# A cross-attention stack on one Trainium2 core: where a layer norm stands among VectorE's softmax steps, and the order of TensorE's products after the last unit

## The chip, the cores and the metric

The kernel runs on one core of one Trainium2 chip. The metric is device time in microseconds of one execution, as the median of several. The engines of the core work side by side, each through its own queue in order, and wait for one another through semaphores: TensorE (PE, matrix products, results in PSUM), VectorE (DVE), ScalarE (ACT), GpSimd (POOL) and SyncE (SP, which issues the DMAs).

## The reference

Four layers follow one another on x (32 batches, 64 tokens, 256 channels) with a context of the same shape: a recurrent layer, an audio-like attention, a small channel attention, and a last layer of two cross attentions and an MLP. The change touches the last one, cut here to what is computed (16 heads of 128; the MLP is 1024 wide; a bias row is added to keys and values as a 65th position):

```python
def _cross_attention(q_in, kv_in, wq, bq, wk, bk, wv, bv, wo, bo, bias_k, bias_v):
    qh = (q_in @ wq + bq).reshape(b, q_len, H, K)
    kh = concatenate([(kv_in @ wk + bk).reshape(b, t, H, K), bias_k])
    vh = concatenate([(kv_in @ wv + bv).reshape(b, t, H, K), bias_v])
    logits = jnp.einsum('bqhk,bthk->bhqt', qh, kh) / sqrt(K)
    ctx = jnp.einsum('bhqt,bthk->bqhk', softmax(logits), vh).reshape(b, q_len, H * K)
    return ctx @ wo + bo

h = _layer_norm(x, ln1_scale, ln1_offset)
x = x + _cross_attention(h, xf_1, ...)
h = _layer_norm(x, ln2_scale, ln2_offset)
x = x + _cross_attention(h, xf_2, ...)
h = _layer_norm(x, ln_mlp_scale, ln_mlp_offset)
return x + (gelu(h @ w_fc1 + b_fc1, approximate=False) @ w_fc2 + b_fc2)
```

## The kernel before

The function attention_mlp holds the last layer; it takes the stretch from about 563 us to the end. The 2048 tokens are cut into 4 groups of 512 (g), the 16 heads into 8 pairs. One unit is one group under one pair of heads; pairs are taken two at a time, so a loop step i has 8 units (j: first pair with groups 0 to 3, second pair with groups 0 to 3), an attention has 4 steps and 32 units, and the layer 64 units. Products of 32-bit numbers are made in three passes over numbers split in two parts (a_hi, a_lo): hi with hi, hi with lo, lo with hi. All orders are written out by hand, engine by engine; the Python loops are unrolled, and nothing is rearranged later.

In a unit j TensorE makes queries(0), keys(0), queries(1), sometimes the transposes of the next layer norm (norm, line 1405), keys(1), project_out of unit j-2 (line 1438, 24 products of 256 columns), the transposes of the probs of unit j-1 (line 1412), the two halves of the values, the scores of unit j (line 1506) and the context of unit j-1 (heads_out, line 1423). All products by three passes except project_out are made on line 1397, those of the MLP's first matrix (fc1) too; fc2 is line 1545.

ScalarE brings queries and keys from PSUM (qT, line 1613; k3T, line 1620), applies the layer norm's scale and offset (affine, line 1590), copies pT, takes square roots for a layer norm (deviation, line 1584), brings the context (c_hi, line 1602) and applies Exp to the scores (line 1641). Exp and the square root need different tables, and ScalarE loads a table when it changes over.

VectorE adds the projected output to the residual stream (add_out, line 1719), takes a layer norm's statistics (stats, lines 1678 and 1681), adds the bias to the values (line 1736), splits the transposed layer norm into two parts (split, lines 1698 and 1700), normalises a group for a layer norm (normalise: a reciprocal on line 1686 and four instructions on line 1691, result xn), takes the maximum of the scores (line 1748) and subtracts it (line 1750, result e, semaphore less_made), makes the remainder c_lo of the context of unit j-1 (ctx_lo_part, line 1710), and after ScalarE's Exp the sum (line 1755), its reciprocal and the probs (line 1759).

A layer norm's groups are normalised only in some units: groups 2 and 3 of the first norm in the first two units of attention 0; groups 0 and 1 of the second norm in the last two units of attention 0, groups 2 and 3 in the first two of attention 1; groups 0 and 1 of the MLP's norm in the last two of attention 1. These are 8 units of 64. The xn of group g is transposed by TensorE in the following unit (norm), scaled by ScalarE, split by VectorE, and then used by queries or, in the MLP, by fc1.

After the last unit, called LAST (the one before it is BEFORE), TensorE goes through an order written out by hand that mixes the last outputs with the first MLP products: project_out(BEFORE), fc1(0), the transposes of the probs of LAST, norm(2,1), fc1(1), heads_out(LAST), fc2(0), project_out(LAST), fc1(2), fc2(1), and so on. VectorE's row there is add_out(BEFORE), stats, the split of gelu(0) (split_gelu, lines 1770 and 1772), c_lo of LAST, split(2,1), normalise(2,2), the split of gelu(1), add_out(LAST), and so on. GpSimd turns raw weights into their two parts (lines 1369 to 1375), one pair at a time.

Of the kernel before, what the change touches and what calls it, by code (L numbers as in the profile page):

```python
# [1232 lines left out]
def attention_mlp(nc, whole, alloc, sem, ps, k):  # L1233
# [3 lines left out]
    with ExitStack() as stack:  # L1237
# [46 lines left out]
        def tiles(g):  # L1284
            return slice(g * GJ, (g + 1) * GJ)
# [5 lines left out]
        def parts(j):  # L1291

            return j % UNITS // GROUPS, j % GROUPS

        def upto(t, g):

            return t * GROUPS + g + 1

        def unit(att, i, j):

            return i * UNITS + (att * ALL + j + 1)

        def head(att, i, j, hd):

            return i * 2 * UNITS + (att * 2 * ALL + 2 * j + hd + 1)
# [6 lines left out]
        def passes(a_hi, a_lo, b_hi, b_lo):  # L1312

            return ((a_hi, b_hi), (a_hi, b_lo), (a_lo, b_hi))
# [14 lines left out]
        BEFORE = (1, ITER - 1, UNITS - 2)  # L1329
# [62 lines left out]
        def _(pe):  # L1392
# [15 lines left out]
            def turn_probs(att, i, j, bank):  # L1408

                pe.wait_ge(s["probs_made"], unit(att, i, j))  # L1410
                for n in range(2 * C):
                    last = pe.transpose(ps[:, bank, n * P:(n + 1) * P], probs[:, 2 * n:2 * n + 2, :], eye[:])  # L1412
                last.then_inc(s["probs_turned"], 1)
# [14 lines left out]
            def project_out(att, i, j, first=False):  # L1428
                pp, g = parts(j)
                pe.wait_ge(s["ctx_lo_made"], unit(att, i, j))  # L1430
                if not first:
                    pe.wait_ge(s["out_added"], unit(att, i, j - 1))
                for t in range(GJ):
                    at = (t % 2 * 2 + t // 2) * P
                    for hd in HEADS:
                        for n, (a, b) in enumerate(passes(c_hi, c_lo, w_hi, w_lo)):

                            last = pe.matmul(ps[:, BO + t // 2, (t % 2) * E:(t % 2 + 1) * E], a[:, hd, at:at + P],  # L1438
                                             b[:, pp, WO + hd * E:WO + (hd + 1) * E], start=hd == 0 and n == 0 and t % 2 == 0,
                                             stop=hd == 1 and n == 2, skip_group_check=True)  # L1440
                last.then_inc(s["out_made"], 1)
# [84 lines left out]
            def fc1(m):  # L1526
                g, f = m // FT, m % FT
                if f == 0:
                    pe.wait_ge(s["split_made"], upto(2, g))
                if m >= 2:  # L1530
                    pe.wait_ge(s["gelu_made"], m - 1)
                terms = [(lambda c, a=a: a[:, c, f * P:(f + 1) * P], lambda c, b=b: b[:, c, g * GT:(g + 1) * GT])
                         for a, b in passes(f1_hi, f1_lo, h_hi, h_lo)]
                products(ps[:, m % 2, :], terms, C).then_inc(s["fc1_made"], 1)

            def fc2(m):
                g, f = m // FT, m % FT
                bank = 2 + g % 2 * 2
                pe.wait_ge(s["gelu_split"], m + 1)
                if f == 0 and g >= 2:  # L1540
                    pe.wait_ge(s["fc2_added"], g - 1)
                for t in range(GJ):
                    three = passes(g_hi, g_lo, f2_hi, f2_lo)
                    for o, (a, b) in enumerate(three):
                        last = pe.matmul(ps[:, bank + t // 2, (t % 2) * E:(t % 2 + 1) * E], a[:, m % 2, t * P:(t + 1) * P],  # L1545
                                         b[:, f, :], start=f == 0 and o == 0 and t % 2 == 0, stop=f == FT - 1 and o == 2,
                                         skip_group_check=True)
                last.then_inc(s["fc2_made"], 1)

            project_out(*BEFORE)  # L1550
            pe.wait_ge(s["v_read"], head(*LAST, 1))
            pe.wait_ge(s["f_ready"], 1)
            fc1(0)
            turn_probs(*LAST, BB)
            pe.wait_ge(s["less_made"], unit(*LAST))
            norm(2, 1)
# [2 lines left out]
            heads_out(*LAST)  # L1559
            pe.wait_ge(s["hT_made"], upto(2, 1))  # L1560
            fc2(0)
            project_out(*LAST)
            fc1(2)
            fc2(1)
            norm(2, 2, BC)
            fc1(3)
# [107 lines left out]
        def _(ve):  # L1674
# [9 lines left out]
            def normalise(t, g):  # L1684
                ve.wait_ge(s["sd_made"], upto(t, g))
                ve.reciprocal(rs[:, tiles(g)], sd[:, tiles(g)])
                ve.drain()
                if t == 2 and g == 0:
                    ve.wait_ge(s["f_ready"], 1)
                for j in range(g * GJ, (g + 1) * GJ):  # L1690
                    last = ve.tensor_scalar(xn[:, j, :], xres[:, j, :], mv[:, j, 0:1], rs[:, j:j + 1], ALU.subtract, ALU.mult)  # L1691
                last.then_inc(s["xn_made"], 1)
# [13 lines left out]
            def ctx_lo_part(att, i, j):  # L1706
                pp, g = parts(j)
                ve.wait_ge(s["ctx_hi_made"], head(att, i, j, 1))
                for hd in HEADS:
                    last = ve.scalar_tensor_tensor(c_lo[:, hd].rearrange("p (a x) -> p a x", a=2),  # L1710
                                                   ps[:, BC:BC + 2, hd * GT // 2:(hd + 1) * GT // 2], hb[:, pp, 3, hd:hd + 1],
                                                   c_hi[:, hd].bitcast(F32).rearrange("p (a x) -> p a x", a=2),
                                                   ALU.add, ALU.subtract)
                last.then_inc(s["ctx_lo_made"], 1)
# [7 lines left out]
            def attention(att):  # L1722
                def units(i, peeled, last):
                    for j in range(UNITS):
                        pp, g = parts(j)
                        first = peeled and att == 0 and j == 0
                        if not (peeled and att == 0 and j < 2):
                            add_out(att, i, j - 2)
                        due = stats_of(att, j, peeled, last)
                        if due:  # L1730
                            stats(*due)
                        if g == 0:
                            ve.wait_ge(s["w_ready"], i * 2 + (att * PAIRS + pp + 1))
                        for half in range(2):
                            ve.wait_ge(s["v_made"], head(att, i, j, half))
                            ve.tensor_tensor(v[:, g % 2, 2 * half:2 * half + 2],  # L1736
                                             ps[:, (BB, BA)[half], :].rearrange("p (t x) -> p t x", t=2),
                                             vb[:, pp:pp + 1, :].broadcast_to([P, 2, 2 * K3]), ALU.add).then_inc(s["v_read"], 1)
                        turn = norm_of(att, j, peeled, last)
                        if turn:  # L1740
                            split(*turn)
                        if due:
                            normalise(*due)
                        elif peeled and att == 0 and j < 2:
                            normalise(0, j + 2)
                        ve.wait_ge(s["scores_made"], unit(att, i, j))
                        scores = ps[:, BS:BS + 2, :].rearrange("p a (b x) -> p (a b) x", x=SW)[:, :, 0:L + 1]
                        ve.tensor_reduce(r3[:, 0, :], scores, AX, ALU.max)
                        ve.drain()
                        ve.tensor_tensor(e[:], scores, r3[:, 0, :].unsqueeze(2).broadcast_to([P, 2 * GJ, L + 1]), ALU.subtract)\  # L1750
                            .then_inc(s["less_made"], 1)
                        if not first:
                            ctx_lo_part(att, i, j - 1)
                        ve.wait_ge(s["exp_made"], unit(att, i, j))
                        ve.tensor_reduce(r3[:, 1, :], e[:], AX, ALU.add)
                        ve.drain()
                        ve.reciprocal(r3[:, 2, :], r3[:, 1, :])
                        ve.drain()
                        ve.tensor_tensor(probs[:], e[:, :, 0:L], r3[:, 2, :].unsqueeze(2).broadcast_to([P, 2 * GJ, L]), ALU.mult)\
                            .then_inc(s["probs_made"], 1)  # L1760
                        if peeled and pp:
                            add_bias(att, g)

                turns(units)

            def split_gelu(m):
# [117 lines left out]
```

## Time and profile before

| | |
|---|---|
| median of 3 runs | 1618.05 us (1617.86 to 1618.66) |
| the profiled execution | 1617.78 us, span 1616.0 us |
| PE busy | 1510.3 us, 93% of the span |
| DVE busy | 997.7 us, 62% |
| ACT busy | 745.7 us, 46% |
| POOL busy | 385.7 us, 24% |
| mean granted TensorE clock | 0.984 of full speed |

The profiled execution lies 0.27 us below the median. The page's chain of waits, the work that ended last followed back to the start, gives TensorE 59% of the span by its own lines and VectorE 3%; the rest of it lies in many small pieces. Busy shares are means over a layer with few TensorE waits and three earlier layers with many, so what a change is worth is read at the place where it acts. The granted clock in the rows is a share of full speed: 1.00 is 2.4 GHz, 0.50 is 1.2 GHz.

### The profile page before, as it was taken

To read this page: it belongs to the slowest core of one execution; us is meant where nothing else is said; L and a number is where in the kernel's file an instruction comes from. 1 tells how busy PE (TensorE), PEld (TensorE's weight loads), DVE (VectorE), ACT (ScalarE), POOL (GpSimd) and SP (SyncE) were. 2 spreads that over 40 slices of the span, in tenths; PEclk is the share of its full clock that TensorE was granted. 3 is DMA by queue.
4 is the path that set the end of the run, shared out by engine and by line. 5 is a ranking of instruction groups with operands and counts; after the bars stand their busy time and mean duration, and the time that the engine had idled before them with its cause. 6 is when DMAs were issued, how large, how long until landed. Compare 5 with 4: busy or idle time off the path is not lost.

```text
span 1616.0 us, 36339 instructions
## 1 busy us (share of the span) xinstructions
PE 1510.3 (93%) x15633; PEld 1283.8 (79%) x15633; DVE 997.7 (62%) x1702; ACT 745.7 (46%) x1355; POOL 385.7 (24%) x453
## 2 busy tenths in 40 slices
PE   7789999998977789999999999989999999999898
PEld 5466766766755678999999999879999999998797
DVE  4788989998895345555444444665544455455753
ACT  3446677678656433333333333543333333334522
POOL 3643553563441130220221122021022022130000
PEclk9899999999998999999999999999999999999999
DMA  7000000000001010100010000000000020000000
GB/s 195 8 8 15 1 15 15 2 14 8 8 1 50 2 66 2 34 15 20 34 35 1 34 34 30 6 34 2 34 34 34 2 86 34 2 1 2 1 27 27
DMA packets 26241, 39.25 MB, mean 24 GB/s; under 512 B 11777, under 2 KB 20833, under 8 KB 23521
## 3 DMA queue, kind: packets, MB, share of 16 engines
q1 hardware_dynamic: 26080, 36.94, 7.1%
q8 instruction: 123, 2.02, 0.5%
q14 instruction: 38, 0.30, 0.1%
HBM read 34.83 MB, written 2.10 MB: 23 GB/s over the span
## 4 chain that ended last, share of the span: by engine, by line
PE 59%; DVE 3%; ACT 1%; DVEq 1%; issue 0%
PE ps L1397 35%; PE ps L1438 11%; PE ps L1423 4%; PE ps L1506 4%; PE ps L1545 3%; PE ps L1412 2%; PE ps L1518 1%; DVE h_lo L1700 1%; PE ps L1405 1%; DVE xn L1691 1%; DVEq L1699 0%; DVE v L1736 0%; DVE xres L1719 0%; DVE st L1678 0%; DVE e L1750 0%
## 5 line engine op out<-in xcount | busy, mean ns | idle before, releaser
L1719 DVE TENSOR_TENSOR xres<-ps,xres 128x1024 f32<-128x1024 f32 x64 | 78.4, 1225 | 261.9 <-PE ps L1438 261.9
L1602 ACT ACTIVATE c_hi<-ps,hb 128x512 fp32r<-128x512 f32 x128 | 81.1, 685 | 268.2 <-PE ps L1423 268.2
L1369 POOL CAST w_hi<-early 128x512 fp32r<-128x512 f32 x60 | 34.5, 618 | 710.3 <-PE ps L1438 704.4
L1438 PE MATMUL ps<-w_hi,c_hi 128*128 128x256 f32 x512 | 144.5, 282 | 6.3 <-DVE c_lo L1710 6.3
L1397 PE MATMUL ps<-w_hi,ctx_hi 128*128 128x256 f32 x512 | 149.1, 291 | 1.3 <-ACT k3T L1620 1.3
L1736 DVE TENSOR_TENSOR v<-ps,vb 128x512 f32<-128x512 f32 x128 | 87.8, 690 | 94.5 <-PE ps L1397 94.5
L1438 PE MATMUL ps<-w_hi,c_lo 128*128 128x256 f32 x512 | 144.1, 281 | 0.0
L1397 PE MATMUL ps<-w_lo,ctx_hi 128*128 128x256 f32 x512 | 144.0, 281 | 0.0
L1438 PE MATMUL ps<-w_lo,c_hi 128*128 128x256 f32 x512 | 143.9, 281 | 0.0
L1397 PE MATMUL ps<-w_hi,ctx_lo 128*128 128x256 f32 x512 | 143.8, 281 | 0.0
L1208 POOL TENSOR_TENSOR work<-rT,work 128x512 f32<-128x512 f32 x64 | 85.0, 1330 | 168.9 <-DVE work L1030 150.8
L1710 DVE SCALAR_TENSOR_TENSOR c_lo<-ps,hb,c_hi 128x512 fp32r<-128x512 f32 x128 | 90.1, 745 | 53.5 <-ACT c_hi L1602 53.5
L1397 PE MATMUL ps<-h_hi,w_hi 128*128 128x512 f32 x256 | 108.5, 424 | 15.3 <-ACT qT L1613 7.6
L1620 ACT ACTIVATE k3T<-ps,hb 128x512 f32<-128x512 f32 x128 | 88.1, 689 | 54.3 <-PE ps L1397 54.3
L1613 ACT ACTIVATE qT<-ps,hb 128x512 f32<-128x512 f32 x128 | 87.9, 686 | 52.8 <-PE ps L1397 52.8
L1596 ACT COPY pT<-ps 128x512 f32<-128x512 f32 x64 | 37.7, 589 | 158.1 <-PE ps L1412 158.1
L1438 PEld LDWEIGHTS ps<-w_hi,c_hi 128*128 128x128 f32 x512 | 97.2, 190 | 9.5 <-DVE c_lo L1710 6.7
L1397 PE MATMUL ps<-ctx_hi,w_hi 128*128 128x512 f32 x256 | 101.9, 398 | 0.0
L1397 PE MATMUL ps<-h_lo,w_hi 128*128 128x512 f32 x256 | 101.6, 397 | 0.0
L1397 PE MATMUL ps<-ctx_lo,w_hi 128*128 128x512 f32 x256 | 101.6, 397 | 0.0
L1397 PE MATMUL ps<-ctx_hi,w_lo 128*128 128x512 f32 x256 | 101.3, 396 | 0.0
L1397 PE MATMUL ps<-h_hi,w_lo 128*128 128x512 f32 x256 | 101.1, 395 | 0.0
(270 smaller groups left out, 3908.7 us busy)
## 6 DMA issues: line engine op xcount, KB each, us to landing
early<-in_w SPq DMA_DIRECT2D x16, 1024.0 KB, 4.9
early<-in_vrows SPq DMA_DIRECT2D x16, 256.0 KB, 5.2
cin<-in_ctx SPq DMA_DIRECT2D x8, 256.0 KB, 3.2
cinb<-in_ctx SPq DMA_DIRECT2D x8, 256.0 KB, 2.7
xn<-in_fc SPq DMA_DIRECT2D x2, 1024.0 KB, 9.5
out<-xres SPq DMA_DIRECT2D x4, 512.0 KB, 2.9
xres<-in_x SPq DMA_DIRECT2D x1, 1792.0 KB, 9.8
wsq<-in_sq SPq DMA_DIRECT2D x1, 1280.0 KB, 7.4
```

Of the source, the lines that this page charges most:

```text
L1208: gp.tensor_tensor(pr[:, d % Q], rT[:], sc[:, d % 2], ALU.mult).then_inc(GR.sem, GR.one(f"read {d}"))
L1397: last = pe.matmul(out, a, b, start=n == 0, stop=n == len(every) - 1)
L1423: last = pe.matmul(ps[w * L:(w + 1) * L, BC + half, (hd * GJ + n) * L:(hd * GJ + n + 1) * L], v[rows, g % 2, n, at:at + L], pT[rows, hd, n ...
L1438: last = pe.matmul(ps[:, BO + t // 2, (t % 2) * E:(t % 2 + 1) * E], a[:, hd, at:at + P], b[:, pp, WO + hd * E:WO + (hd + 1) * E], start=hd ...
L1506: done = pe.matmul(ps[h * L:(h + 1) * L, BS + hd, t * SW:t * SW + L + 1], qT[:, hd, (2 * t + h) * L:(2 * t + h + 1) * L], kT[:, hd, place, :],
L1545: last = pe.matmul(ps[:, bank + t // 2, (t % 2) * E:(t % 2 + 1) * E], a[:, m % 2, t * P:(t + 1) * P], b[:, f, :], start=f == 0 and o == 0 ...
L1602: act.activation(c_hi[:, hd].rearrange("p (a x) -> p a x", a=2), ps[:, BC:BC + 2, hd * GT // 2:(hd + 1) * GT // 2], ACT.Identity, bias=hb[ ...
L1613: act.activation(qT[:, hd], ps[:, BA, :], ACT.Identity, bias=hb[:, pp, 0, hd:hd + 1])\
L1620: act.activation(kT[:, hd, :, 0:L], ps[:, BB, :].rearrange("p (b l) -> p b l", b=GB), ACT.Identity, bias=hb[:, pp, 1, hd:hd + 1]).then_inc ...
L1710: last = ve.scalar_tensor_tensor(c_lo[:, hd].rearrange("p (a x) -> p a x", a=2), ps[:, BC:BC + 2, hd * GT // 2:(hd + 1) * GT // 2], hb[:, ...
L1719: ve.tensor_tensor(xres[:, tiles(g), :], ps[:, BO:BO + 2, :].rearrange("p a (b x) -> p (a b) x", x=E), xres[:, tiles(g), :], ALU.add).then ...
L1736: ve.tensor_tensor(v[:, g % 2, 2 * half:2 * half + 2], ps[:, (BB, BA)[half], :].rearrange("p (t x) -> p t x", t=2), vb[:, pp:pp + 1, :].br ...
```

## The change

VectorE: within a unit, normalise of the next group moves from ahead of the maximum of the scores to behind c_lo, just ahead of the wait for Exp. This acts in the 8 units that contain a normalise. TensorE: after the last unit fc1(0), with its two waits, moves ahead of project_out(BEFORE), and fc1(2) moves ahead of project_out(LAST). Nothing is added or taken away.

```diff
@@ tensor: after the last unit
-            project_out(*BEFORE)
             pe.wait_ge(s["v_read"], head(*LAST, 1))
             pe.wait_ge(s["f_ready"], 1)
             fc1(0)
+            project_out(*BEFORE)
             turn_probs(*LAST, BB)
...
             fc2(0)
+            fc1(2)
             project_out(*LAST)
-            fc1(2)
             fc2(1)
@@ vector: in every unit
                         if turn:
                             split(*turn)
-                        if due:
-                            normalise(*due)
-                        elif peeled and att == 0 and j < 2:
-                            normalise(0, j + 2)
                         ve.wait_ge(s["scores_made"], unit(att, i, j))
...
                         ve.tensor_reduce(r3[:, 0, :], scores, AX, ALU.max)
...
                         if not first:
                             ctx_lo_part(att, i, j - 1)
+                        if due:
+                            normalise(*due)
+                        elif peeled and att == 0 and j < 2:
+                            normalise(0, j + 2)
                         ve.wait_ge(s["exp_made"], unit(att, i, j))
```

VectorE in the unit LAST, before, from the second half of the split (h_lo) to the probs; r3, rs3, xn3, e3 and probs3 are the tiles r, rs, xn, e and probs of the trace:

```order
L1700 TENSOR_TENSOR h_lo<-xn3,h_hi 128x2x512
L1686 RECIPROCAL rs3<-sd3 128x4 [waits sd_made]
L1691 TENSOR_SCALAR xn3<-xres,xres_mv,rs3 128x256 x4
L1748 TENSOR_REDUCE r3<-ps 128x8 [waits scores_made]
L1750 TENSOR_TENSOR e3<-ps,r3 128x520
L1710 SCALAR_TENSOR_TENSOR c_lo<-ps,hb,c_hi 128x512 [waits ctx_hi_made]
L1755 TENSOR_REDUCE r3<-e3 128x8 [waits exp_made]
L1757 RECIPROCAL r3<-r3 128x8
L1759 TENSOR_TENSOR probs3<-e3,r3 128x512
```

The same stretch of VectorE's row in the changed kernel, whose lines 1744 and 1746 are 1748 and 1750 of before:

```order
L1700 TENSOR_TENSOR h_lo<-xn3,h_hi 128x2x512
L1744 TENSOR_REDUCE r3<-ps 128x8 [waits scores_made]
L1746 TENSOR_TENSOR e3<-ps,r3 128x520
L1710 SCALAR_TENSOR_TENSOR c_lo<-ps,hb,c_hi 128x512 [waits ctx_hi_made]
L1686 RECIPROCAL rs3<-sd3 128x4 [waits sd_made]
L1691 TENSOR_SCALAR xn3<-xres,xres_mv,rs3 128x256 x4
L1755 TENSOR_REDUCE r3<-e3 128x8 [waits exp_made]
L1757 RECIPROCAL r3<-r3 128x8
L1759 TENSOR_TENSOR probs3<-e3,r3 128x512
```

The five instructions of normalise have gone from ahead of the wait for the scores to ahead of the wait for Exp; maximum, subtraction and c_lo now follow the split at once.

TensorE after the last unit's scores, before: the context of BEFORE (line 1423), project_out(BEFORE) (line 1438), fc1(0) (line 1397, first weights f1_hi and f1_lo), the transposes of probs (line 1412); of the 24 and 6 products only the first stand here:

```order
L1423 MATMUL ps<-pT,v3 64x64 x32
L1438 MATMUL ps<-w_hi,c_hi 128x256 [waits out_added,ctx_lo_made]
L1438 MATMUL ps<-w_lo,c_hi 128x256
...
L1397 MATMUL ps<-h_hi,f1_hi 128x512 [waits split_made,f_ready,v_read]
L1397 MATMUL ps<-h_lo,f1_hi 128x512
...
L1412 MATMUL ps<-eye,probs3 128x128 [waits probs_made]
```

The same place in the changed kernel:

```order
L1423 MATMUL ps<-pT,v3 64x64 x32
L1397 MATMUL ps<-h_hi,f1_hi 128x512 [waits split_made,f_ready,v_read]
L1397 MATMUL ps<-h_lo,f1_hi 128x512
...
L1438 MATMUL ps<-w_hi,c_hi 128x256 [waits out_added,ctx_lo_made]
L1438 MATMUL ps<-w_lo,c_hi 128x256
...
L1412 MATMUL ps<-eye,probs3 128x128 [waits probs_made]
```

The six products of fc1(0) and their wait for the split (split_made) have gone ahead of the wait for c_lo (ctx_lo_made).

## Rows read from the trace of the kernel before

**Rows 1.** The page's first line.

```profile
span 1616.0 us, 36339 instructions
```

**Rows 2.** Waits of TensorE: who for whom, us in total, times, longest us.

```profile
PE ps L1397 <- ACT qT L1613: 7.6, 7, 1.4
...
PE ps L1397 <- DVE h_lo L1700: 6.7, 6, 2.4
PE ps L1438 <- DVE c_lo L1710: 6.3, 2, 5.1
```

**Rows 3.** Chain of waits, 1486 to 1512 us: start, us, engine, tile, line, instructions.

```profile
1488.65 1.40 PE ps L1397 x6
1490.05 2.84 PE ps L1438 x24
...
1503.46 5.49 PE ps L1438 x24
1508.95 1.77 PE ps L1397 x6
```

**Rows 4.** Stretches of 1 us: busy by engine, then the granted clock.

```profile
1070.00:1071.00 1.00, 1.00 (x3) 0.81 (x3) 1.00 (x2) 0.00 (x0) 1.00 (x2) 0.50 0.00 0
1503.00:1504.00 1.00, 0.54 (x2) 0.54 (x3) 1.00 (x2) 1.00 (x1) 0.00 (x0) 0.50 0.00 0
```

**Rows 5.** VectorE's timeline in LAST: start, us, line, operation, tiles.

```profile
1497.94 1.22 DVE L1700 TENSOR_TENSOR h_lo<-xn,h_hi 128x1024 fp32r<-128x1024 f32 x1
1499.08 0.17 DVE L1686 RECIPROCAL rs<-sd 128x4 f32<-128x4 f32 x1
1499.33 1.38 DVE L1691 TENSOR_SCALAR xn<-xres,xres_mv,rs 128x256 f32<-128x256 f32 x4
1500.62 0.69 DVE L1748 TENSOR_REDUCE r<-ps 128x8 f32<-128x520 f32 x1
...
1502.01 1.40 DVE L1710 SCALAR_TENSOR_TENSOR c_lo<-ps,hb,c_hi 128x512 fp32r<-128x512 f32 x2
...
1504.36 0.69 DVE L1759 TENSOR_TENSOR probs<-e,r 128x512 f32<-128x512 f32 x1
```

**Rows 6.** TensorE's timeline: the transposes of the probs of LAST.

```profile
1510.56 0.60 PE L1412 MATMUL ps<-eye,probs 128*128 128x128 f32 x4
```

**Rows 7.** TensorE's timeline at the start of three units.

```profile
608.07 0.39 PE L1397 MATMUL ps<-ctx_hi,w_lo 128*128 128x512 f32 x1
609.56 0.50 PE L1397 MATMUL ps<-h_hi,w_hi 128*128 128x512 f32 x1 [1.10 <-ACT qT L1613]
...
611.08 1.04 PE L1405 MATMUL ps<-eye,xn 128*128 128x128 f32 x8
...
1037.44 0.50 PE L1397 MATMUL ps<-h_hi,w_hi 128*128 128x512 f32 x1 [1.09 <-ACT qT L1613]
...
1075.53 0.50 PE L1397 MATMUL ps<-h_hi,w_hi 128*128 128x512 f32 x1 [1.38 <-ACT qT L1613]
```

**Rows 8.** ScalarE's timeline: Exp in two units, brackets hold idle time before it.

```profile
1036.17 0.64 ACT L1641 ACTIVATE e<-e 128x520 f32<-128x520 f32 x1 [1.15 <-DVE e L1750]
...
1484.85 0.64 ACT L1641 ACTIVATE e<-e 128x520 f32<-128x520 f32 x1
```

**Rows 9.** VectorE's timeline: normalise beside GpSimd's conversion.

```profile
1069.81 3.04 DVE L1691 TENSOR_SCALAR xn<-xres,xres_mv,rs 128x256 f32<-128x256 f32 x4
```

**Rows 10.** Line 1748 in the whole trace: shortest, median and longest, in ns.

```profile
L1748 DVE TENSOR_REDUCE r<-ps x64: 687/700/701, 592.1 to 1500.6; 128x8 f32<-128x520 f32 x64
```

**Rows 11.** VectorE's and TensorE's timelines behind heads_out(LAST).

```profile
1516.09 1.41 DVE L1710 SCALAR_TENSOR_TENSOR c_lo<-ps,hb,c_hi 128x512 fp32r<-128x512 f32 x2 [2.85 <-ACT c_hi L1602]
...
1521.36 0.69 DVE L1772 TENSOR_TENSOR ctx_lo<-qT,ctx_hi 128x512 fp32r<-128x512 f32 x1
1521.97 1.22 DVE L1719 TENSOR_TENSOR xres<-ps,xres 128x1024 f32<-128x1024 f32 x1
...
1517.56 0.39 PE L1438 MATMUL ps<-w_hi,c_hi 128*128 128x256 f32 x1 [1.20 <-DVE c_lo L1710]
```

## The prediction, made before the changed kernel ran

> **What bounds the kernel now.** I read the page first: the profiled execution took 1617.78 us, 1616.0 of them the span [rows 1], and TensorE is busy in 93% of that by the page's first table. So a microsecond is won only where TensorE stands still, and the view of who waited for whom, cut to TensorE, was read next [rows 2]. In the part that the change touches three of its lines matter: 5.1 us in one piece for c_lo at line 1438, 7.6 us in seven pieces for qT at line 1397, 6.7 us in six pieces for h_lo at line 1397. The chain of waits and the timelines then say which instruction of VectorE or ScalarE stands behind each.
>
> The long piece is in the last unit. TensorE is idle for 5.1 us before project_out(BEFORE) [rows 2], which starts at 1503.46 [rows 3], and the granted clock falls from 2.4 to 1.2 GHz while it is idle: at 1503 us it is 0.50 [rows 4]. So the stall is paid twice. The 24 products of project_out take 5.49 us there, against 2.84 us one unit earlier [rows 3]. What TensorE waits for is VectorE, which from 1497.94 on works without a gap: split of group 0 (h_lo), normalise(2,1), maximum, subtraction, c_lo, then the sum and probs [rows 5]. normalise(2,1) stands between 1499.08 and 1500.62, that is 1.54 us, ahead of the scores and c_lo, though nothing needs its result before norm(2,1), which stands behind the transposes of probs at 1510.56 [rows 6].
>
> The seven pieces for qT are boundaries between units. Where a unit contains a normalise, its e (scores less maximum) is late by the same 1.54 us, ScalarE's Exp is late, and the next qT stands behind Exp in ScalarE's queue. I call these places A (592 us), B (607), C (1035), D (1053), E (1073); two more, at 1018 and 1484, are the units before C and before the last.
>
> **The change part by part.** No instruction is added or removed, no DMA moves, and the queues of SP and GpSimd are not touched.
>
> *normalise behind scores and c_lo, at A to E.* Maximum, subtraction and Exp come 1.54 us earlier. What this wins is bounded by TensorE itself. At B the last of the products of keys(0) starts at 608.07 [rows 7]; six such products run in 1.40 us [rows 3], 0.23 us apart, so queries(1) could start at 608.30 and starts at 609.56: 1.26 us to win, less than 1.54, so TensorE is the limit. A and D have the same rows to within 0.03 us. Three times 1.26 is 3.8 us. At C Exp waited 1.15 us for e, with ScalarE's table load for it right before that wait [rows 8], so Exp can come at most 1.15 us earlier, and I take the 1.1 us for which TensorE idled [rows 7]. At E normalise ran while GpSimd was converting weights and took 3.04 us instead of 1.38 [rows 5, 9], so e moves by more than TensorE can use; the last product of keys(0) there leaves about 1.5 us (1.38 of idle time as shown [rows 7] and the 0.1 to 0.2 by which a product's modelled end lies behind the next one's start). At 1018 and 1484 nothing is won: Exp starts at 1484.85 with no idle time before it, directly behind its table load [rows 8], so ScalarE, not e, sets it. Sum: 3.8 + 1.1 + 1.5 = 6.4 us. Bounds: the idle times as shown are 1.10 at B (A and D within 0.02), 1.09 and 1.38 [rows 7], together 5.8; the full shift of 1.54 at all five gives 7.7.
>
> What waits behind normalise now? The sum over e and probs; probs are wanted only by the transposes after the next unit's project_out, some 5 us later. And norm of the next group: at B it starts 1.52 us behind queries(1) [rows 7], hence at about 609.8 after the change, while normalise would end at about 609.6 (c_lo stands 1.39 us behind the maximum [rows 5]; the maximum moves to where normalise stood, and normalise takes its 1.54 us behind c_lo). So the cover is thin, 0.2 us at B and D, a little more at C, over 1 us at A, E and before the last unit. If it is gone, every tenth late is a tenth lost.
>
> At E the maximum, the subtraction and c_lo would now run while GpSimd is busy. All 64 maxima took 687 to 701 ns [rows 10], those beside a weight conversion among them, so I let these keep their time. If maximum and subtraction were stretched like normalise, by 3.04/1.38, they would take 1.7 us more, and e would still come 1.4 us earlier, close to the 1.5 that I count.
>
> *normalise behind c_lo in the last unit, and fc1(0) ahead of project_out(BEFORE).* h_lo ends at 1497.94 + 1.22 = 1499.16. fc1(0) needs it and can run from there for 1.40 us (six products of the same shape [rows 3]), to 1500.6. c_lo ends at 1502.01 + 1.40 - 1.54 = 1501.87 [rows 5]. project_out(BEFORE) then runs 1501.92 to 1504.76, at the full clock. VectorE does the same work in another order without a gap, so probs are ready when they were, at 1504.36 + 0.69 = 1505.05, and become what is late next: the transposes of probs start at 1505.09, not at 1510.56 [rows 6]. That is 5.47 us, and I take 5.5. Of these about 2.4 are c_lo and fc1(0) filling the hole, the rest the clock that does not fall.
>
> Everything behind hangs on these transposes: heads_out, c_hi, c_lo of LAST, and VectorE's chain from 1516.09 on. VectorE's work ahead of that c_lo (add_out(BEFORE), stats, the first split of gelu) began when project_out ended, at 1508.95 [rows 3], and can now begin at 1505.05, only 3.9 us earlier. But it ended 2.85 us before c_lo could start [rows 11], and 5.5 - 3.9 = 1.6 of that is enough. So all of it moves by 5.5.
>
> For the clock the trace offers three gaps. It fell in the gap of 5.12 us, and also at E, where TensorE idled 2.4 us for h_lo [rows 2] and ran at 0.50 [rows 4]; it stayed through the gaps of 1.1 to 1.4 us [rows 7, 11]. The change leaves 0.9 us before fc1(0) and 1.2 us between fc1(0) and project_out. Each lies with those that were harmless, so I take no fall, and the gain is the full 5.5; together they come near the harmful one, which is the first rival. [...]
>
> *fc1(2) ahead of project_out(LAST).* TensorE idles 1.20 us before project_out(LAST) for c_lo, and fc1(2), 1.40 us, fits there [rows 11]. But fc2(1) waits for the split of gelu(1), which VectorE starts at 1521.36 at the end of a chain without a gap since c_lo at 1516.09 [rows 11]. That chain does not move, so the 1.2 us of idle time only go to fc2(1). project_out(LAST) ends some 0.2 us later than before against c_lo, but add_out(LAST) stands behind the same VectorE chain (1521.97) about 1.1 us after it, so nothing is lost. Value 0; the ends are a gain of 1.2 and a loss of 0.2.
>
> **Sum.** 1617.78 - 6.4 - 5.5 = 1605.9 for a profiled execution. The median of the runs was 1618.05, 0.27 above it, so 1606.1 us.
>
> **The rivals.**
> 1. The clock falls in the tail all the same. The two short gaps and the short fc1(0) between them form one weak stretch. project_out(BEFORE) would cost 5.49 instead of 2.84 [rows 3], and the time is 1606.1 + 2.7 = 1608.8. For it: the 2.4 us gap at E was enough. Against it: fc1(0) stands in the middle, and gaps as short as either of the two left the clock at full.
> 2. Only the tail pays. norm waits at A to E for what queries(1) no longer waits for, since normalise now ends just ahead of it: 1606.1 + 6.4 = 1612.5. Against it are the 0.2 us and more worked out above.
> 3. Only A to E pay. The tail holds another wait that I read wrongly (probs, or pT on ScalarE): 1606.1 + 5.5 = 1611.6. Against it: VectorE's and ScalarE's rows there show that c_lo alone held project_out.
> 4. Slower. normalise, last in VectorE's row, makes norm late, TensorE stands still behind it in order, and the clock falls. A wait of 2.4 us, as the one at E [rows 2], and after it products at half clock, 2.65 us more as for project_out [rows 3], are 5.05 us; at B, C and D that is 15.2 against a gain of 11.9, so 1606.1 + 15.2 = 1621.3. It decides once normalise ends some 1.5 us later at each of the three than its rows say. The trace has one such case, 1.66 us at E beside GpSimd [rows 5, 9], and GpSimd is busy at E alone.
>
> **How the numbers follow.** The forecast has a chance of 0.76, rival 1 0.12, rival 2 0.05, rival 3 0.03, rival 4 0.02; 0.02 is for no change at all. The range goes down to 1604.2 (the full shift at A to E and something of fc1(2)) and up to 1609.4 (the clock in the tail, and a few tenths late at B and D). About 0.2% or 3.2 us is what can be told from no change. Faster is the forecast with rivals 1 to 3, 0.96, of which I keep 0.02 back for a reading that fails in both halves: faster 0.94, same 0.03, slower 0.03.
>
> **What would show it.** In the profile after: queries(1) at A, B, D and E without a wait for qT, at 1018 and 1484 with the wait that they have now; norm without a wait for xn at B and D; fc1(0) starting right behind h_lo and before c_lo; project_out(BEFORE) in about 2.8 us and a granted clock of 1.00 there; the transposes of probs waiting for VectorE; fc2(1) waiting about 1.3 us for the split of gelu(1). The prediction is wrong if project_out(BEFORE) takes over 4 us, if TensorE waits for xn, or if the transposes of probs still start more than 8 us behind h_lo.

## The result, and the profile after

The changed kernel took 1609.65 us in the median of 6 runs (1605.51 to 1610.68) against 1618.16 us for the kernel before (1616.51 to 1619.28, 6 runs): a ratio of 0.9942, 95% interval 0.9929 to 0.9956. Two later sets of six runs gave 0.9917 (0.9898 to 0.9935) and 0.9918 (0.9893 to 0.9943). The change is faster by 0.6 to 0.8%. The prediction was 1606.1 us with a range of 1604.2 to 1609.4: the direction and, by the ratio (0.9942 x 1618.05 = 1608.7), the range hold, but the median of the runs lies 0.25 us above the range. By the two later ratios it would be 1604.6 and 1604.8 us. The kernel before spread as well: in the later sets it ran from 1615.87 to 1628.33 us. The profiled execution took 1605.51 us, where 1605.9 was worked out for one.

The whole time turned out to be a coarse scale for this change, because the layers before the last one vary from run to run. A better one is the last layer alone, from the last add of the layer before it to the end of the span. This is where it starts in the trace of before, of after, and of the changed kernel once more (called again below), VectorE's timeline each:

```profile
560.68 0.75 DVE L1139 SCALAR_TENSOR_TENSOR xres<-ps,blo,x 128x512 f32<-128x512 f32 x1 [6.49 <-PE ps L373]
```

```profile
560.60 0.75 DVE L1139 SCALAR_TENSOR_TENSOR xres<-ps,blo,x 128x512 f32<-128x512 f32 x1 [6.49 <-PE ps L373]
```

```profile
569.61 0.75 DVE L1139 SCALAR_TENSOR_TENSOR xres<-ps,blo,x 128x512 f32<-128x512 f32 x1 [6.49 <-PE ps L373]
```

With the spans of 1616.0, 1603.7 and 1612.7 us the last layer took 1055.3, 1043.1 and 1043.1 us. So the change is worth 12.2 us, and the 9 us between the two executions of the changed kernel lie before its last layer. Every profile below is read on this scale; the pieces are worked out from the starts of h_lo and c_lo of LAST in VectorE's timelines:

| kernel | layer, us | start to h_lo(LAST) | h_lo to c_lo(LAST) | c_lo(LAST) to end |
|---|---|---|---|---|
| before | 1055.3 | 937.3 | 18.2 | 99.9 |
| changed | 1043.1 | 930.6 | 12.6 | 99.8 |
| units_only | 1047.1 | 929.8 | 17.4 | 99.8 |
| dve_only | 1045.8 | 930.5 | 15.4 | 99.9 |
| pe_only | 1054.1 | 938.9 | 15.4 | 99.8 |
| tail_filled | 1044.1 | 930.7 | 13.6 | 99.8 |
| fc2_undone | 1043.1 | 930.7 | 12.6 | 99.8 |
| norm_late | 1051.6 | 939.5 | 12.2 | 99.8 |
| keys_first | 1036.5 | 924.0 | 12.6 | 99.9 |
| keys_last | 1035.1 | 922.9 | 12.3 | 99.9 |

Who kept TensorE waiting in the last layer, after the change (us in total, times, longest):

```profile
PE ps L1397 <- DVE h_lo L1700: 7.7, 7, 2.4
...
PE ps L1545 <- DVE ctx_lo L1772: 2.3, 4, 1.3
PE ps L1397 <- ACT qT L1613: 1.8, 2, 0.9
...
PE ps L1438 <- DVE c_lo L1710: 1.0, 1, 1.0
...
PE ps L1412 <- DVE probs L1759: 0.2, 1, 0.2
```

Against [rows 2], five of the seven waits for qT are gone and the other two kept their 0.9 us; c_lo has gone from 6.3 to 1.0 us; h_lo has one more, the one ahead of fc1(0); ctx_lo has taken over what fc1(2) freed; and the transposes of probs now wait for VectorE, if only for 0.2 us.

VectorE's timeline in LAST, after, to hold against [rows 5]:

```profile
1491.24 1.23 DVE L1700 TENSOR_TENSOR h_lo<-xn,h_hi 128x1024 fp32r<-128x1024 f32 x1
1492.38 0.69 DVE L1744 TENSOR_REDUCE r<-ps 128x8 f32<-128x520 f32 x1
...
1493.76 1.40 DVE L1710 SCALAR_TENSOR_TENSOR c_lo<-ps,hb,c_hi 128x512 fp32r<-128x512 f32 x2
...
1495.33 1.39 DVE L1691 TENSOR_SCALAR xn<-xres,xres_mv,rs 128x256 f32<-128x256 f32 x4
...
1497.66 0.69 DVE L1759 TENSOR_TENSOR probs<-e,r 128x512 f32<-128x512 f32 x1
```

c_lo starts 2.52 us behind h_lo, before 4.07; probs start 6.42 us behind it, as before. TensorE's timeline there, brackets holding the idle time:

```profile
1492.61 0.47 PE L1397 MATMUL ps<-h_hi,f_hi 128*128 128x512 f32 x1 [0.97 <-DVE h_lo L1700]
...
1495.22 0.38 PE L1438 MATMUL ps<-w_hi,c_hi 128*128 128x256 f32 x1 [0.98 <-DVE c_lo L1710]
...
1498.41 0.66 PE L1412 MATMUL ps<-eye,probs 128*128 128x128 f32 x4 [0.20 <-DVE probs L1759]
...
1509.88 0.39 PE L1545 MATMUL ps<-f_hi,ctx_hi 128*128 128x256 f32 x1 [1.31 <-DVE ctx_lo L1772]
```

The 5.1 us hole of before [rows 2] is now two of just under 1 us with fc1(0) between them. project_out(BEFORE) takes 2.99 us, 1495.22 to 1498.21, and the granted clock stays at 1.00 throughout (the column after POOL's):

```profile
1495.00:1496.00 1.00, 0.78 (x6) 0.79 (x7) 0.92 (x5) 1.00 (x1) 0.00 (x0) 1.00 0.00 0
1496.00:1497.00 1.00, 1.00 (x11) 1.00 (x10) 1.00 (x4) 0.91 (x2) 0.00 (x0) 1.00 0.00 0
```

At place B, where TensorE stood for 1.10 us [rows 7], its timeline after runs through, and norm follows without a wait in brackets:

```profile
606.62 0.39 PE L1397 MATMUL ps<-ctx_hi,w_lo 128*128 128x512 f32 x1
606.86 0.39 PE L1397 MATMUL ps<-h_hi,w_hi 128*128 128x512 f32 x1
...
608.31 1.06 PE L1405 MATMUL ps<-eye,xn 128*128 128x128 f32 x8
```

```profile
606.78 1.38 DVE L1691 TENSOR_SCALAR xn<-xres,xres_mv,rs 128x256 f32<-128x256 f32 x4
```

VectorE finishes that xn at 608.16, 0.15 us before norm starts. The cover is as thin as predicted. The first product of queries(1) at C and at E, after, to hold against the last two lines of [rows 7]:

```profile
1033.56 0.50 PE L1397 MATMUL ps<-h_hi,w_hi 128*128 128x512 f32 x1
...
1068.75 0.58 PE L1397 MATMUL ps<-h_hi,w_hi 128*128 128x512 f32 x1
```

### The profile page after: what moved, and what is told of

Read it like the earlier page. It is cut to its first block, busy times and chain, and to the rows that moved or that the text cites. A ratio compares the mean times of both kernels' runs of the same rounds, so it can differ in the third digit from the quotient of the medians.

```text
span 1603.7 us, 36339 instructions
## 1 busy us (share of the span) xinstructions
PE 1506.6 (94%) x15633; PEld 1281.4 (80%) x15633; DVE 996.3 (62%) x1702; ACT 746.3 (47%) x1355; POOL 386.4 (24%) x453
## 4 chain that ended last, share of the span: by engine, by line
PE 60%; DVE 2%; ACT 1%; DVEq 1%; issue 0%
PE ps L1397 36%; PE ps L1438 11%; PE ps L1423 4%; PE ps L1506 4%; PE ps L1545 3%; PE ps L1412 2%; PE ps L1518 1%; DVE h_lo L1700 1%; PE ps L1405 1%; DVEq L1699 0%; DVE v L1736 0%; ACT xn L1590 0%; DVE xres L1719 0%; ACT c_hi L1602 0%; DVE st L1678 0%
```

## The experiments

All the edits below are against the changed kernel, except for pe_only and units_only, which are told against before.

**The changed kernel again (again, again2).** No edit.

> The changed kernel once more, for its spread: six runs gave 1605.5 to 1610.7 us, the kernel before 1616.5 to 1619.3. Theory 1 (the clock in the tail): runs near 1610.5 us are those in which the granted clock falls to 1.2 GHz in or right behind the two short gaps of the tail, before fc1(0) and before project_out(BEFORE); if this profile is of a long run it shows project_out(BEFORE) at over 4 us instead of 2.7, and the rest as in the first profile. Theory 2 (the clock at the unit boundaries): a long run shows low clock at several of the waits for h_lo at A to E, the tail at 1.00. Theory 3 (the layers before 560 us): a long run differs from a short one before 560 us already. Either way the runs lie between 1605 and 1611 us.

> The changed kernel a third time, to see whether the whole time is blurred by the layers before the last one. Theory: the last layer takes 1043.1 us to within 0.2 whatever the whole time is, and the last layer's start follows the time at 1.2 GHz before it (560.6 us with 37.5 us of low clock, 569.6 with 61.4): the ratio to the kernel before comes out anywhere from 0.990 to 0.996. Rival: part of the spread is in the last layer, whose time differs from 1043.1 us by over 1 us.

Measured: 1609.0 us (1606.5 to 1614.5) and 1610.2 us (1606.5 to 1615.1); the profiled executions had spans of 1612.7 and 1613.3 us, and last layers of 1043.1 us both. The layer's clock and waits are those of the first profile; theories 1 and 2 have nothing to explain. The runs reached 1614.5 and 1615.1 us, beyond the 1611 expected of the first. What differs comes before 160 us, for instance here (stretches of 20 us, first the changed kernel's first profile, then again):

```profile
40.00:60.00 20.00, 12.96 (x58) 7.15 (x56) 15.94 (x29) 8.10 (x15) 12.52 (x15) 0.79 0.05 14
60.00:80.00 20.00, 17.16 (x104) 11.98 (x100) 12.90 (x30) 11.62 (x25) 12.34 (x15) 1.00 0.00 1
```

```profile
40.00:60.00 20.00, 13.72 (x52) 6.86 (x50) 17.24 (x29) 6.82 (x13) 11.92 (x14) 0.69 0.05 14
60.00:80.00 20.00, 19.54 (x80) 11.94 (x81) 6.20 (x14) 6.73 (x15) 10.98 (x14) 0.54 0.00 1
```

Between 60 and 80 us the granted clock is 1.00 in one execution and 0.54 in the other, of the same program. Summed over stretches of 1 us, the time at 1.2 GHz before the last layer's start was 37.5 us in the profiles of before, after and keys_first, which start it at 560.7, 560.6 and 560.4 us; 51.2 us in tail_filled and norm_late (566.3 and 566.3); 61.4 us in again and again2 (569.6 and 570.2). Before 160 us after has 20.5 of its 37.5 us and again 44.4 of its 61.4; behind that both have 17. The other five profiles lie between and beyond in nearly the same order: pe_only 40.9 us (561.1), dve_only 44.4 (562.2), keys_last 51.2 (565.5), fc2_undone 54.6 (566.1), units_only 68.3 (571.7). Theory 3 is what happens; why the clock differs there stays open.

**VectorE's half at A to E only (units_only).** Against before:

```diff
-                        if due:
+                        if (att, i, j) == LAST:
                             normalise(*due)
-                        elif peeled and att == 0 and j < 2:
-                            normalise(0, j + 2)
...
                             ctx_lo_part(att, i, j - 1)
+                        if (att, i, j) == LAST:
+                            pass
+                        elif due:
+                            normalise(*due)
+                        elif peeled and att == 0 and j < 2:
+                            normalise(0, j + 2)
```

> normalise behind c_lo in seven of the eight units, not in LAST; TensorE's order as before. Theory (the terms add): about 6.4 to 6.9 us less than before, 1611.5 us, with the tail as before: 5.1 us of waiting for c_lo and project_out(BEFORE) at 5.5 us. Rival (only the tail pays, A to E give it back at norm): 1617 to 1618 us. If the spread of the changed kernel comes from its tail, this one has the spread of before, under 3 us.

Measured: 1612.5 us in the median (ratio 0.9939, 0.992 to 0.9958). Its layer took 8.2 us less than before, 7.4 of it up to h_lo of LAST. So A to E pay, and the rival falls. The part about the spread was wrong: this kernel, with before's tail, ran from 1609.9 to 1620.6 us. Two differences are the clock's. Its tail is 0.8 us shorter than before's with the same work: both spend 6.8 us at 1.2 GHz there, but 2.3 us of that fall on the idle time ahead of project_out(BEFORE), against 0.5 in before. And its way to h_lo of LAST is 0.8 us shorter than the changed kernel's, 0.7 of it ahead of norm at A already, because this execution was not at 1.2 GHz at the layer's start. The same 48 products of the identity there, in the changed kernel and in units_only:

```profile
563.13 7.22 PE L1518 MATMUL ps<-eye 128*128 128x128 f32 x48 [2.57 <-PEq L148]
```

```profile
574.25 5.60 PE L1518 MATMUL ps<-eye 128*128 128x128 f32 x48 [2.57 <-PEq L148]
```

So 6.6 us, from two executions that both had that stretch, is the better figure for A to E than 7.4.

**VectorE's half everywhere (dve_only), TensorE's half alone (pe_only).** The first is the changed kernel with this and the order of fc1(2) undone, the second is before with both made:

```diff
-            project_out(*BEFORE)
             pe.wait_ge(s["v_read"], head(*LAST, 1))
             pe.wait_ge(s["f_ready"], 1)
             fc1(0)
+            project_out(*BEFORE)
```

> VectorE's half of the change in all eight units, TensorE's order as before. Theory: A to E as in units_only, and in LAST c_lo 1.5 us earlier, so TensorE waits 3.6 us for it instead of 5.1; the clock falls there still in most runs, so 1.5 us less than units_only, 1610 us. Rival (the shorter gap keeps the clock up): 4 to 5 us less than units_only, 1607 us.

> TensorE's half of the change alone, VectorE's order as before. The last layer, from the last add of the layer before it, took 1055.3 us before and 1043.1 changed. Theory: A to E do not move (937.3 us up to h_lo of LAST); fc1(0) fills part of the 5.1 us wait, c_lo comes when it came before, a gap of 2.8 us is left. If the clock stays up, project_out(BEFORE) takes 2.8 us, the transposes of probs come 4.2 us earlier and the layer takes 1051.1 us; if it falls, project_out takes 5.5 us and the layer 1053.7. Rival (the halves do not add: without the earlier c_lo the tail wins nothing): 1055.3.

Measured: dve_only 1614.2 us (ratio 0.9955, 0.9937 to 0.9973), pe_only 1619.0 us (0.999, 0.9969 to 1.001). In the tail, from h_lo to c_lo of LAST, either half wins 2.8 us of 18.2 and both together 5.5: the two wins add. The whole times are too coarse for this: dve_only's median lies above that of units_only, though its layer is 1.3 us shorter. In both half versions the clock still falls, for 3.4 us, where before spends 6.8 us at 1.2 GHz and the changed kernel none. dve_only's tail is 2.0 us shorter than that of units_only, between its theory (1.5) and its rival (4 to 5). It leaves one gap, in TensorE's timeline:

```profile
1496.75 0.51 PE L1438 MATMUL ps<-w_hi,c_hi 128*128 128x256 f32 x1 [3.57 <-DVE c_lo L1710]
```

pe_only has fc1(0) between two gaps, and the clock falls behind the second:

```profile
1501.37 0.47 PE L1397 MATMUL ps<-h_hi,f_hi 128*128 128x512 f32 x1 [0.97 <-DVE h_lo L1700]
...
1505.53 0.39 PE L1438 MATMUL ps<-w_hi,c_hi 128*128 128x256 f32 x1 [2.53 <-DVE c_lo L1710]
...
1509.99 0.60 PE L1412 MATMUL ps<-eye,probs 128*128 128x128 f32 x4
```

```profile
1507.00:1508.00 1.00, 1.00 (x7) 1.00 (x6) 0.11 (x1) 0.00 (x0) 0.00 (x0) 0.50 0.00 0
```

project_out(BEFORE) took 4.46 us there (1505.53 to 1509.99) and 4.47 in dve_only. Both of pe_only's cases, with and without a fall, were half right: the clock fell, but only when project_out was under way. Its rival falls, since the tail wins without the earlier c_lo.

pe_only also has an unexpected row: A to E cost 1.65 us more than in before, though nothing was changed there. It is place E. In this execution the products behind the wait for h_lo ran at full clock, waited 2.81 us for qT, not 1.38 [rows 7], and the clock fell behind that:

```profile
1070.12 0.50 PE L1397 MATMUL ps<-h_hi,w_hi 128*128 128x512 f32 x1 [2.37 <-DVE h_lo L1700]
...
1076.00 0.50 PE L1397 MATMUL ps<-h_hi,w_hi 128*128 128x512 f32 x1 [2.81 <-ACT qT L1613]
```

```profile
1077.00:1078.00 1.00, 1.00 (x4) 0.72 (x4) 0.65 (x1) 0.00 (x0) 0.00 (x0) 0.50 0.42 162
```

So what place E costs before the change depends on where in it the clock falls, and with it what the change wins there, in a single execution by 1 to 2 us.

**Idle time of the tail filled (tail_filled).**

The function idle also gets the PSUM bank as an argument, which is not shown:

```diff
             pe.wait_ge(s["v_read"], head(*LAST, 1))
+            idle(8, BB)
             pe.wait_ge(s["f_ready"], 1)
             fc1(0)
+            idle(8, BB)
             project_out(*BEFORE)
```

> The changed kernel with eight products of the identity with itself, 0.9 us together, in each of the two short gaps of the tail (before fc1(0) and before project_out(BEFORE)); their result is never read. Theory 1: TensorE is busy through the tail, the clock stays, and all runs lie at 1605 to 1606.5 us. Theories 2 and 3: the spread stays as it is without them, 1605 to 1611 us, median about 1609. If the products are in the way, up to 0.3 us more than the shortest runs.

Measured: 1611.1 us (1606.7 to 1612.5), the tail 1.0 us longer than the changed kernel's. The eight products were sixteen instructions in the trace and took 2.05 us, more than the gap:

```profile
1497.30 2.05 PE L1518 MATMUL ps<-eye 128*128 128x128 f32 x16
```

So they stood in the way, and there was no fall to prevent: in no profile of a kernel with both halves does the clock fall in the tail. The spread stayed.

**fc1(2) put back (fc2_undone).**

```diff
-            fc1(2)
             project_out(*LAST)
+            fc1(2)
```

> The changed kernel with fc1(2) back behind project_out(LAST). Theory (the second product is worth nothing): the last layer takes 1043.1 us, within 0.2; TensorE waits 1.2 us for c_lo before project_out(LAST) and about 0.5 us before fc2(1), where the changed kernel waits 1.31 us before fc2(1) alone. Rival (it fills a wait that counts): 1.2 us more, 1044.3.

Measured, in one execution of 1611.0 us: layer 1043.1 us, equal to the changed kernel's. The second move is worth nothing; TensorE waits before project_out(LAST) again, for 0.90 us and not 1.2, and the trace shows no wait before fc2(1), where about 0.5 us was expected:

```profile
1510.85 0.39 PE L1438 MATMUL ps<-w_hi,c_hi 128*128 128x256 f32 x1 [0.90 <-DVE c_lo L1710]
```

**normalise one place later (norm_late).** The four lines of normalise moved behind probs:

```diff
-                        if due:
-                            normalise(*due)
-                        elif peeled and att == 0 and j < 2:
-                            normalise(0, j + 2)
...
                             .then_inc(s["probs_made"], 1)
+                        if due:
+                            normalise(*due)
+                        elif peeled and att == 0 and j < 2:
+                            normalise(0, j + 2)
```

> The changed kernel with normalise one place further back, behind probs. Theory (norm of the next group has 0.2 to 1.2 us of cover): xn comes about 1.7 us later, norm makes TensorE wait for xn at A (0.9 us), B, C, D (1.5 each), 1018 and 1484 (1.2 each) and hardly at E; the last layer takes some 7 us more, 1050 us. Rival (norm has cover to spare): 1043 us, and the order behind c_lo is as good as any later one.

Measured, in one execution of 1619.7 us: layer 1051.6 us, 8.5 us more. norm waits at A, B, 1018, C, D and 1484 for 1.02, 1.52, 1.19, 1.33, 1.55 and 1.18 us, at E not at all; A and B in TensorE's timeline:

```profile
601.86 1.06 PE L1405 MATMUL ps<-eye,xn 128*128 128x128 f32 x8 [1.02 <-DVE xn L1691]
...
616.85 1.06 PE L1405 MATMUL ps<-eye,xn 128*128 128x128 f32 x8 [1.52 <-DVE xn L1691]
```

That is place by place, to within 0.2 us, what was expected from a cover of 0.2 to 1.2 us. The loss ahead of LAST is 8.9 us, more than the 7.8 us of waits, as norm comes 0.1 to 0.2 us later at each place than its wait shows. In LAST alone the later place wins 0.4 us, since probs no longer wait behind it.

**A way on (keys_first, keys_last).** The largest wait left is that for h_lo. The main lines of TensorE's part of keys_first (ScalarE brings keys(0) of these units ahead of Exp of the unit before, and keys(1) ahead of queries(1)):

```diff
+                        if ahead:
+                            keys(0)
+                            pe.wait_ge(s["split_made"], upto(att, g))
+                            queries(0)
+                            pe.wait_ge(s["k_read"], head(att, i, j, 0))
+                            keys(1)
...
```

> A way on: in the units whose queries wait for h_lo (groups 1 to 3 of the first attention's first pair, all four of the second's) TensorE makes keys(0) ahead of that wait, then queries(0), keys(1), queries(1), and ScalarE brings keys(0) ahead of Exp of the unit before. Theory: keys(0), 1.4 us, fills the waits for h_lo (1.6, 0.5, 0.9, 1.2, 2.4 and twice 0.5 us), 5 to 6 us less: the last layer takes 1037 to 1038 us, 1.5 less still if the clock no longer falls at E; about 1603 us in the median. Rival (the wait only moves to qT or k3T on ScalarE, as Exp stands in its queue): 1042 to 1044 us.

> keys_first with normalise of LAST alone behind probs, so that the transposes of probs no longer wait for VectorE but for project_out(BEFORE), 0.3 to 0.4 us earlier. Theory: from h_lo of LAST to c_lo of LAST 12.2 us instead of 12.6 (12.21 was seen with normalise behind probs everywhere), the rest as in keys_first, the last layer 1036.1 us. Rival (norm(2,1) waits for xn): 1036.5 us or more.

Measured: keys_first 1600.95 us (ratio to before 0.9879, 0.9851 to 0.9907), layer 1036.5 us; keys_last, in another set, 1603.5 us (0.9881, 0.9855 to 0.9906), layer 1035.1 us. Both beat the changed kernel; between the two the runs tell no difference. keys_first's 6.6 us come from the waits for h_lo, 7.7 us in seven pieces in the changed kernel, of which 1.4 come back as waits for qT, and from the clock at E, which no longer falls:

```profile
PE ps L1407 <- ACT qT L1632: 3.2, 5, 0.9
...
PE ps L1407 <- DVE h_lo L1729: 1.8, 2, 1.0
```

Place E in the changed kernel, then in keys_first:

```profile
1066.00:1067.00 1.00, 1.00 (x3) 0.75 (x3) 1.00 (x2) 1.00 (x2) 0.82 (x1) 0.50 0.00 0
```

```profile
1062.00:1063.00 1.00, 1.00 (x6) 0.82 (x5) 1.00 (x3) 0.80 (x3) 1.00 (x2) 1.00 0.00 0
```

keys_last's tail is 0.3 us shorter, as expected; its other 1.1 us lie before LAST: the clock was low at the layer's start in the profile of keys_first and not in that of keys_last.

## Why the prediction was right

**normalise at A to E: 6.4 us worked out, 6.6 measured.** Counted from the layer's start, queries(1) at B comes 48.88 us behind it before (609.56 - 560.68) and 46.26 after (606.86 - 560.60): 2.62 us for A and B, 2.5 worked out. At C the sum has grown to 3.80 (queries(1) at 1033.56 after), so C pays 1.18, 1.1 worked out. At E it is 6.70 (queries(1) at 1068.75), so D and E pay 2.90, 2.8 worked out. The limit was TensorE's own products, as said: they now follow without a gap. What the single term of E hides is the clock, as pe_only showed: against that execution A to E would have won 8.3 us. That 1.5 was right is therefore partly luck, of these two executions.

**What waits behind normalise now.** No wait for xn at A to E, with 0.15 us left at B (the one wait for xn in the layer, 0.5 us in the MLP, stood there before as well). norm_late shows that this is a real edge: 1.65 us further back (counted in LAST from h_lo) costs 8.9 us ahead of LAST. Rivals 2 and 4 rested on such lateness, and it did not come about; at E normalise even ran in 1.38 us, not 3.04 [rows 9], and here GpSimd's conversion was over at 1066.8 us, before it started at 1067.3.

**The tail: 5.5 us worked out, 5.53 measured** from h_lo to c_lo of LAST (18.15 to 12.62 us). fc1(0), c_lo and the transposes stand where they were worked out, probs are late next, and the two gaps, 0.97 and 0.98 us, left the clock up: it is at 1.00 in all seven profiles that have both. So rival 1 did not come about. The clock fell around the waits of 5.12 us in before and units_only, 3.57 in dve_only and 2.53 in pe_only. The Trainium skill (TensorE: Matmul & The Clock Gate, "HAM oscillation — how this bites in real kernels") shows a kernel whose bursts of products each start at half clock, behind waits of about 3 to 5 us. The traces agree at 3.57 and 5.12 us, and show the fall at shorter waits as well: 2.53 us in pe_only, and 2.4 at E [rows 2, 4]. About 2.9 of the 5.5 us are the clock: project_out(BEFORE) and fc1(0) together took 7.10 us before (1503.46 to 1510.56 [rows 3, 6]), and 2.84 + 1.40 = 4.24 at full clock [rows 3]. The halves won 2.78 and 2.77 us, which add up to the whole; each alone leaves a gap and 3.4 us at 1.2 GHz. That the gap brings the fall is read from these profiles; no run filled the hole of the kernel before with other products to show it by itself.

**fc1(2): 0 worked out, 0 measured.** fc2(1) waits 1.31 us after, 1.3 was predicted, and fc2_undone gives the same 1043.1 us.

**The sum: 11.9 worked out, 12.2 measured on the layer.** The step that failed is the last one, from the profiled execution to the median: "The median of the runs was 1618.05, 0.27 above it, so 1606.1 us". It took the place of a profiled execution within the runs to be the same before and after. But the layers ahead of the last one start it at 560.4 to 571.7 us in the profiles made here, mostly according to the clock granted before. The first profiles of both kernels were at the short end, with the same 37.5 us at 1.2 GHz; that their whole times differ by little more than the last layer's 12.2 us was luck. Of the six runs of the changed kernel two were near its profile (1605.5, 1606.5) and four 3.5 to 5.2 us above. The range of 5 us was drawn from costs in the last layer, and did not allow for a spread of 11 us ahead of it, which three runs of before, 0.8 us apart, had not shown.

## What to carry to other kernels

Work whose result is wanted one unit later belongs behind the instructions that release the other engines, as far back as the next wait for it allows; compare where its result would end with where the waiter would start after the change, not before it. A hole of several microseconds on TensorE can be paid twice, once as idle time and once as products at half clock behind it, and two half measures can each leave a gap behind which the clock falls; here either won half of what both won together. Where a kernel has a part whose clock varies from run to run, measure a change on the part that it touches.

## What was not expected

The identity products on 32-bit floats were two instructions each in the trace: sixteen took 2.05 us. The time at 1.2 GHz ahead of the last layer was between 37.5 and 61.4 us in executions of one and the same kernel, and the layer's start moved by 9.6 us with it (560.6 to 570.2).
